# A routed group's layer norm statistics, one attention step earlier

### What does this kernel compute?

```python
def _layernorm(x, axis=-1, eps=1e-05):
    m = jnp.mean(x, axis=axis, keepdims=True)
    v = jnp.var(x, axis=axis, keepdims=True)
    return (x - m) / jnp.sqrt(v + eps)
...
        logits = xt @ gate_w.T + gate_b
        top_v, top_i = jax.lax.top_k(logits, TOP_K)
        h0 = jnp.einsum('td,ehd->eth', xt, w0) + b0[:, None, :]
        h1 = jnp.einsum('td,ehd->eth', xt, w1) + b1[:, None, :]
        act = h0 * jax.nn.silu(h1)
        out_all = jnp.einsum('eth,edh->etd', act, w2) + b2[:, None, :]
...
    x = x + 0.5 * _L0_ffn_ref(_layernorm(x, axis=-1), ...)
    x = x + _L0_attn_ref(_layernorm(x, axis=-1), ...)
    x = x + 0.5 * _L0_ffn_ref(_layernorm(x, axis=-1), ...)
```

### Which lines change?

The four tiles' moments of the group to come are taken at places 10 and 13 of the step before the group's first, and its variance at place 14; they were at places 0, 1 and 2 of the first step. The wait for the two batches' output stands at place 13. On GpSimd the group's three small operations move from behind the first gather to the head of the step, ahead of `pool_piece2`.

```diff
@@ -972,7 +972,7 @@
 
 
     AT = dict(turned=9, xT=11, otok0=13, project=15, mT=2, otok1=6, oTs=9, out=11, values3=1, values0=5,
-              logits=UR + 3, positions=UR + 8, cols=UR + 15)
+              logits=UR + 3, positions=UR + 8, cols=UR + 15, moments0=10, moments1=13, variance=14)
     USES = {MISC_A: ("positions", "turned", "xT", "otok0", "project"), MISC_B: ("mT", "logits", "otok1", "oTs", "out", "cols")}
     BATCH = dict(project=2, xT=2, mT=-1, otok1=-3, oTs=-3, out=-3, otok0=-2)
     ROUTE = 5
@@ -1296,15 +1296,15 @@
             pool.memset(va[i][:, :, :, DH:DH + 1], 1.0).then_inc(v_init, 1)
 
     def pool_step(pool, s, sl):
+        g, u = turn(s, 0)
+        if u == 0:
+            route["pool_rstd"](pool, GROUPS + g)
         if valid(s + 1):
             pool_piece2(pool, s + 1)
         if s == 0:
             pool_rstd(pool, s + 2)
         if valid(s + 4):
             pool_gather(pool, s + 4, 0)
-        g, u = turn(s, 0)
-        if u == 0:
-            route["pool_rstd"](pool, GROUPS + g)
         if s > 0 and valid(s + 2):
             pool_rstd(pool, s + 2)
         if valid(s + 4):
@@ -1400,12 +1400,14 @@
             if k == UR - 1 and valid(s):
                 dve_m(dve, s)
             g, u = turn(s, k)
-            if u == 0:
-                dve.wait_ge(x_updated, 2 * g + 2)
-            if u in range(2):
-                route["dve_moments"](dve, GROUPS + g, range(u * TG // 2, (u + 1) * TG // 2))
-            if u == 2:
-                route["dve_variance"](dve, GROUPS + g)
+            coming, ahead = turn(s + 1, k)
+            if ahead == AT["moments0"]:
+                route["dve_moments"](dve, GROUPS + coming, range(TG // 2))
+            if ahead == AT["moments1"]:
+                dve.wait_ge(x_updated, 2 * coming + 2)
+                route["dve_moments"](dve, GROUPS + coming, range(TG // 2, TG))
+            if ahead == AT["variance"]:
+                route["dve_variance"](dve, GROUPS + coming)
             if u == UR + 3:
                 route["dve_best"](dve, GROUPS + g)
             if u == UR + 4:
```

### What did one profiled run look like?

How to read it: one execution, slowest core, us unless ns; L and a number is a source line. 1 busy time by engine, 2 the same in 40 slices (tenths; PEclk the granted TensorE clock), 3 DMA queues, 4 the chain that set the end, 5 groups by cost and what they waited for, 6 DMA issues and landing times.

```text
span 785.4 us, 14606 instructions
## 1 busy us (share of the span) xinstructions
PE 604.5 (77%) x4465; PEld 401.6 (51%) x4465; DVE 419.4 (53%) x1578; ACT 362.7 (46%) x867; POOL 372.2 (47%) x458
## 2 busy tenths in 40 slices
PE   4147887779999777987786978887996777999950
PEld 3136776669988233333333424332323666888740
DVE  6536342613333877777776767767413533443425
ACT  1113232225554157675756666656552434454530
POOL 3863522870140664466666564513222465555550
PEclk9998887889999569898989788978655798999985
DMA  8555324356552221122111211110030244455419
GB/s 285 178 161 164 123 86 143 124 150 217 175 167 88 71 63 53 47 60 61 51 56 57 58 55 45 57 44 23 15 96 8 94 149 154 160 162 166 135 62 321
DMA packets 66155, 86.02 MB, mean 110 GB/s; under 512 B 11424, under 2 KB 46976, under 8 KB 66080
## 3 DMA queue, kind: packets, MB, share of 16 engines
q1 hardware_dynamic: 53312, 63.29, 25.1%
q0 software_dynamic: 8640, 17.97, 7.6%
q10 hardware_dynamic: 4128, 3.83, 1.4%
HBM read 31.85 MB, written 30.56 MB: 79 GB/s over the span
## 4 chain that ended last, share of the span: by engine, by line
PE 53%; issue 14%; DVE 7%; another core or an unknown queue 7%; ACT 7%; SPq 5%; DMA 3%; POOL 3%; ACTq 0%; POOLq 0%; DVEq 0%
PE ps L722 18%; PE ps L736 9%; PE ps L1035 7%; PE ps L1066 6%; ACT attn_pt L1169 3%; PE ps L1106 2%; PE ps L711 2%; SPq L1450 2%; SPq L1454 1%; PE ps L1051 1%; PE ps L360 1%; PE ps L737 1%; DMA second_y<-y_tokens 1%; POOL y_tokens L829 1%
## 5 line engine op out<-in xcount | busy, mean ns | idle before, releaser
L1351 DVE TENSOR_REDUCE attn_nm<-ps 128x2 f32<-128x512 f32 x256 | 169.1, 685 | 60.5 <-PE ps L1051 50.2
L1169 ACT ACTIVATE attn_pt<-ps 128x512 f32<-128x512 f32 x256 | 147.0, 594 | 107.2 <-PE ps L1035 93.1
L793 DVE SCALAR_TENSOR_TENSOR experts_act<-ps,route_cols,experts_silu 128x256 f32<-128x256 f32 x170 | 79.6, 482 | 199.4 <-ACT experts_silu L757 144.8
L722 PE MATMUL ps<-experts_xT,experts_w 128*128 128x256 f32 x680 | 181.4, 414 | 0.4 <-ACT experts_xT L763 0.4
L468 POOL DMA_INDIRECT x_rows<-route_xn,route_rows x128 | 125.1, 977 | 111.0 <-DVE route_rows L452 75.5
L722 PEld LDWEIGHTS ps<-experts_xT,experts_w 128*128 128x128 f32 x680 | 133.7, 207 | 18.8 <-ACT experts_xT L763 0.8
L1035 PE MATMUL ps<-attn_qa,attn_ka 64*128 64x256 bf16 x512 | 107.8, 312 | 43.1 <-ACT attn_pt L1169 22.7
L736 PE MATMUL ps<-w_table,experts_act 128*128 x680 | 109.2, 300 | 41.2 <-ACT experts_y_tokens L769 22.1
L757 ACT ACTIVATE experts_silu<-ps,route_cols 128x256 f32<-128x256 f32 x170 | 78.1, 477 | 99.0 <-PE ps L722 70.1
L736 PEld LDWEIGHTS ps<-w_table,experts_act 128*128 128x128 f32 x680 | 96.9, 205 | 46.2 <-issue 44.5
L1051 PE MATMUL ps<-attn_ka,attn_qa 64*128 64x256 bf16 x512 | 106.2, 310 | 6.0 <-DMA attn_qa<-kq_pieces 3.1
(11 more groups left out here) (173 smaller groups left out, 709.3 us busy)
## 6 DMA issues: line engine op xcount, KB each, us to landing
experts_w<-w_table SPq DMA_DIRECT2D x85, 256.0 KB
experts_x<-x_rows SPq DMA_DIRECT2D x85, 132.0 KB
y_rows<-experts_y_tokens SPq DMA_DIRECT2D x46, 128.0 KB, 1.8
x_rows<-no_rows SPq DMA_DIRECT2D x24, 132.0 KB
kq_pieces<-attn_kqp SPq DMA_DIRECT2D x16, 192.0 KB
x_rows<-route_xn,route_rows POOLq DMA_INDIRECT x128
second_y<-y_tokens SPq DMA_DIRECT2D x8, 256.0 KB, 7.0
second_y<-y_tokens ACTq DMA_DIRECT2D x8, 256.0 KB, 7.7
```

Source lines behind the costliest of these rows:

```text
L722: mm = pe.matmul(ps[:, q % 2 * 2 + k, w * SLOTS:(w + 1) * SLOTS], m["w"][:, q % WR, at + k * P:at + (k + 1) * P], m["xT"][:, q % 2], start ...
L793: nc.vector.scalar_tensor_tensor(out=m["act"][:, q % 2, k], in0=ps[:, q % 2 * 2 + k, SLOTS:2 * SLOTS], scalar=route["col"](part, at, CH + ...
L1169: nc.scalar.activation(pt[:, g % 2, j, :], ps[:, SBK[h % 2], :], ACT.Exp, scale=SCALE).then_inc(exp_done, 1)
L1351: nc.vector.tensor_reduce(nm[:, qc, 2 * pair:2 * pair + 2], ps[:, SA[(UR * b + k) % len(SA)], :].rearrange("p (j t) -> p j t", t=S), AX.X, ...
```

### What were the times without the change?

| What | Before |
|---|---|
| Time, median of 3 runs | 677.22 us (676.42 to 680.09) |
| Span of the profiled execution (no time of its own was kept for it) | 785.4 us |
| PE busy | 604.5 us (77%) |
| DVE busy | 419.4 us (53%) |
| POOL busy | 372.2 us (47%) |
| ACT busy | 362.7 us (46%) |
| Mean granted TensorE clock | 0.847 |
| Chain that ended last, by engine | PE 53%, issue 14%, DVE 7%, ACT 7% |
| Stretch 388.8:409.2, the step ahead of a routed group's: PE, DVE, ACT, POOL busy | 16.83, 15.67, 12.35, 12.85 of 20.40 us |
| Stretch 409.2:430.2, the group's first step: PE, DVE, ACT, POOL busy | 15.05, 14.57, 14.01, 14.47 of 21.00 us |

### Did it help?

Run time went up by 1.9%.

The changed kernel takes 692.42 us in the median of 6 runs (683.01 to 698.62), the kernel before 676.31 us in the 6 runs beside them (674.0 to 680.09). The ratio is 1.0193, with a 95% interval from 1.0125 to 1.0262: slower by 1.9%, some 13 us. The forecast of 675.7 us, in a range of 671.5 to 680.0, missed.

The account below looks back on a forecast made before the run. No single engine was taken as full; the chain of waits ran through PE and, after place 4, ScalarE, with the routed statistics off it. Sum: 677.2 - 1 - 1 + 0.5 = 675.7 us, range 671.5 to 680.0.

Parts of the forecast that it names:

- The piece and the operands come about 1.7 us later: GpSimd in a routed step: the power (1.05 us) and two small operations stand ahead of the third piece, delaying it 1.7 us.
- They are loaded a step of some 20 us ahead, so I expect no cost: Operands loaded from the third piece: some 20 us of slack absorbs the 1.7 us delay, so no cost.
- The way named to the other side: Next step's first scores: the piece's 1.7 us delay arrives through the operands' load, a third shows in seven steps, 681 us.
- its own sum of 675.7: Whole kernel: 677.2 - 1 - 1 + 0.5 = 675.7 us, with the late third piece charged nothing.
- 0.5 us for DVE: Cost in the sum for DVE's 1.6 us moved to the step ahead; the text estimates next step's first work 0.3 us late.
- ScalarE's norm gains little, all its waits come to 2.0 us: ScalarE in attention: waits for the negated mean, 2.0 us in all, go away; half on the path would gain 1 us.
- the moved statistics fit into the idle time at the end of the step ahead: DVE, end of the step ahead: two idle stretches between maxima take most of the moved 1.6 us.
- the 1 us that was to be gained: DVE's freer start of seven steps: some tenths of a us each, an estimated 1 us in all.

### Why was the prediction wrong?

The main cause, shown by the edit that takes it away: in the change, GpSimd makes the group's three numbers, 1.64 us, ahead of the third piece of the next batch's operands. With the third piece first and all else as in the change, the kernel took 675.52 us against 674.12 (ratio 1.0009, 0.9969 to 1.0048), where the change has 1.0193: the order of these operations alone is worth some 12 us. The third piece is late in four steps, and 4 x 1.64 = 6.6 us, beside 7.4 us more in the profile between the first and the last batch's maxima. The rest of the price lies behind these steps: 4.5 us of the profile where no third piece is made and TensorE runs at a mean clock of 0.74 instead of 0.85. What causes that was not isolated; with GpSimd's part of the change taken back the profile shows the same stretch (28.7 us, before 24.2) in a kernel that costs half a per cent.

- "The piece and the operands come about 1.7 us later" was right in size, 1.64 us, but in four steps of the seven: in the first group's GpSimd is done before the piece can be made, and the last two groups have no piece. "They are loaded a step of some 20 us ahead, so I expect no cost" is the step that failed. That slack was argued from the length of a step and not read from the queue. SyncE stores the pieces, waits for them, issues 12 operand loads and then the 4 loads of the row maxima for the next step's first scores; in one pair of steps the whole round from piece to scores takes 15.7 us, in a step of 15.7 us, and begins 4 us into it; in two others it takes 14.3 and 14.4 us. PE's waits for that load rose from 10.2 to 23.2 us, and all its idle time ahead of these scores from 28.3 to 33.9 us.
- The way named to the other side, the late piece reaching the next scores and giving 681 us, was the right way with the wrong share and count: it assumed a third of the delay in seven steps, some 4 us, and in four steps all of it shows, with the later stretch at a low clock on top. It also added these 4 us to 677.2 and not to its own sum of 675.7, which would have given 679.7, inside the range; and the sum charges 0.5 us for DVE where the text has 0.3. The load that ended the wait was that of the maxima, and not the operands.
- "ScalarE's norm gains little, all its waits come to 2.0 us" was wrong by a factor of six. The profile read for it spans 785.4 us for a kernel of 677 us; in a profile of 675.4 us those waits are 12.0 us, and the change does take them away. But the gain is given back: in one pair of steps the group's first fell from 19.5 to 15.7 us, and the next begins with PE waiting 4.7 us for the queue and grew from 17.6 to 25.7 us. Even with the third piece first, where the waits for the mean are 0.4 us, nothing was won.
- DVE: that the moved statistics fit into the idle time at the end of the step ahead, with little lost or won, was about right. With DVE's part alone the kernel took 678.31 us against 674.12, ratio 1.005 (1.0003 to 1.0097), so the 1 us that was to be gained didn't show.
- The clock was left out. Behind the wait of 4.7 us TensorE worked at a granted 0.50 for over 10 us. Runs of the kernel before at a mean clock of 0.908 took 675.8 to 678.0 us, and a run of the changed kernel at 0.911 took 683.0 us, 5 to 7 us more. Against a straight line through the 19 runs of the kernel before (an estimate: 3.4 us for each 0.01 of mean clock), the changed kernel's runs at 0.901, 0.905 and 0.911 are 7 to 11 us too long. So half of the loss and more stands at an equal mean clock. In the two profiles PE is idle for 7.0 us more and busy for 5.8 us more. How much of the second part the waits cause through the clock was not isolated.

An attempt to take the maxima off the end of the queue failed: with the maxima loaded ahead of the operands the changed kernel took 692.53 us against 672.86 (ratio 1.0323), and PE waited 30.2 us for the operands in place of the maxima. The last item of the queue sets the wait, whichever it is. That the loss would vanish with a shorter queue follows from this reading but wasn't tried.

### What carries over to other kernels?

An operation that looks harmless at the head of an engine's step is charged with everything queued behind what it delays: follow the delayed tile through the issuing queue to the last transfer that the next step needs, and compare that round with the step's length, as it will be after the change. If the round is then as long as the step, freeing another engine inside the step wins nothing, and a small delay at the head is paid in full. Count the steps in which the delay bites, too: a wait that was there anyway hides it. And when a profile's span doesn't match the timed runs, its waits can be off by far more than its span, so sizes of waits shouldn't be taken from it.

### What did the runs show of the hardware?

- A transfer of 4 KB costs SyncE's queue nearly as much as one of 48 KB: 0.63 to 0.67 us for each load of the maxima (4 KB), 0.69 to 0.74 us for the loads of 48 KB, 0.62 to 0.64 us for those of 32 KB, and only 0.42 to 0.43 us for those of 16 and 24 KB. The 16 loads of a step take 10.2 us of queue in all (363.18 to 373.42), and the last lands 1.8 to 3.7 us after its issue begins.
- After PE had been idle for 4.7 us, the granted clock was 0.50 from 375.1 to 385 and 0.72 in the mean of the next 5 us, with PE 89 to 95% busy, and was back at 1.00 from 390 on: a wait of 4.7 us was followed by over 10 us of matmuls at 1.2 GHz. Behind the last batch's maxima it also fell to 0.50 without such a wait: PE was busy for 83% of the stretch from 485.57 to 491 in the changed kernel, and the clock was 0.50 from 491 to 514.
